# A packed table of expert and weight slot for the routed tiles, and token placement one round later

**Trace summary.** The page is one execution under the profiler, slowest core; times in us unless marked ns, Lnnn a source line. Parts: engine busy times, 40 slices in busy tenths (PEclk is TensorE's granted clock), DMA queues, the critical chain, the costliest instruction groups (busy, mean ns, idle before and its releaser), DMA issues. The chain is left out here.

```text
span 3335.4 us, 60575 instructions
## 1 busy us (share of the span) xinstructions
PE 2854.0 (86%) x17738; PEld 2505.9 (75%) x17800; DVE 2097.9 (63%) x5092; ACT 1673.4 (50%) x4311; POOL 1613.2 (48%) x1890
## 2 busy tenths in 40 slices
PE   5999999987677717999999998699999998767771
PEld 4888888876677716888888887588888887667771
DVE  6555555556455567887888886655555554745555
ACT  4555555544433305676666765555555554433330
POOL 2535344443570676676676765223232322357067
PEclk9999999999999968999999999799999999889995
DMA  3424243112561421000000000100000000256143
GB/s 131 160 80 149 94 142 101 56 64 97 187 219 58 142 77 36 1 20 8 17 11 7 14 1 1 39 1 14 14 14 14 13 1 2 96 192 218 55 139 101
DMA packets 149678, 232.39 MB, mean 70 GB/s; under 512 B 17586, under 2 KB 123699, under 8 KB 142963
## 3 DMA queue, kind: packets, MB, share of 16 engines
q1 hardware_dynamic: 91936, 113.57, 10.1%
q0 software_dynamic: 25312, 85.55, 8.3%
q10 hardware_dynamic: 32114, 29.24, 2.6%
HBM read 134.20 MB, written 94.11 MB: 68 GB/s over the span
## 5 line engine op out<-in xcount | busy, mean ns | idle before, releaser
L575 POOL TENSOR_TENSOR f2at_e<-f2at_e,f2at_rden 128x512 f32<-128x512 f32 (+3 forms) x256 | 176.3, 720 | 477.1 <-DVE f2at_rden L1019 477.1
L575 POOL TENSOR_TENSOR f1at_e<-f1at_e,f1at_rden 128x512 f32<-128x512 f32 (+3 forms) x256 | 176.3, 718 | 369.1 <-DVE f1at_rden L1019 361.0
L575 POOL TENSOR_TENSOR aa_e<-aa_e,aa_rden 128x512 f32<-128x512 f32 (+3 forms) x256 | 214.1, 864 | 138.4 <-DVE aa_rden L1026 138.4
L848 ACT ACTIVATE f1at_e<-f1at_s_ps,f1at_nmax 128x512 f32<-128x512 f32 (+3 forms) x256 | 132.7, 525 | 126.4 <-DVE f1at_nmax L993 126.4
L848 ACT ACTIVATE f2at_e<-f2at_s_ps,f2at_nmax 128x512 f32<-128x512 f32 (+3 forms) x256 | 132.7, 525 | 126.2 <-DVE f2at_nmax L993 126.2
L993 DVE TENSOR_REDUCE f1at_nmax<-f1at_s_ps 128x1 f32<-128x512 f32 (+3 forms) x256 | 113.2, 483 | 101.3 <-PE f1at_s_ps L701 101.3
L993 DVE TENSOR_REDUCE f2at_nmax<-f2at_s_ps 128x1 f32<-128x512 f32 (+3 forms) x256 | 113.1, 483 | 100.0 <-PE f2at_s_ps L701 99.9
L1010 DVE CUSTOM_DVE_ANT_0 aa_e<-aa_s_ps,block_mask 128x384 f32<-128x384 f32 (+3 forms) x256 | 120.5, 490 | 72.4 <-PE aa_s_ps L86 64.6
L1036 DVE TENSOR_TENSOR f2at_pt_lo<-f2at_t_ps,f2at_pt_hi 128x384 fp32r<-128x384 f32 (+1 forms) x192 | 103.7, 595 | 96.3 <-ACT f2at_pt_hi L866 96.3
L1036 DVE TENSOR_TENSOR f1at_pt_lo<-f1at_t_ps,f1at_pt_hi 128x384 fp32r<-128x384 f32 (+1 forms) x192 | 103.6, 595 | 96.2 <-ACT f1at_pt_hi L866 96.2
L972 DVE SCALAR_TENSOR_TENSOR aa_relu_z<-aa_exp_z,aa_relu_z 128x512 f32<-128x512 f32 x128 | 155.1, 1212 | 6.2 <-ACT aa_relu_z L837 6.2
(11 more groups left out here) (538 smaller groups left out, 11690.5 us busy)
## 6 DMA issues: line engine op xcount, KB each, us to landing
yrows<-f1at_zero SPq DMA_DIRECT2D x21, 1792.0 KB, 8.9
wsplit<-f1at_split_cut POOLq DMA_DIRECT2D x16, 1088.0 KB
f1m_ws<-wsplit SPq DMA_DIRECT2D x16, 1088.0 KB, 7.4
f2m_ws<-wsplit SPq DMA_DIRECT2D x16, 1088.0 KB, 7.4
yrows<-f1m_yo ACTq DMA_DIRECT2D x111, 128.0 KB
yrows<-f2m_yo ACTq DMA_DIRECT2D x111, 128.0 KB
f1at_split_raw<-wraw_in POOLq DMA_DIRECT2D x18, 608.0 KB, 6.3
wshared<-f1at_split_cut POOLq DMA_DIRECT2D x2, 1088.0 KB
```

What stands on the lines that cost most here:

```text
L575: last = pool.tensor_tensor(w, w, rden[:, n % 2, int(linear), i:i + 1].to_broadcast([P, WIDTH[i]]), ALU.mult)
L848: last = act.activation(e[:, buf, E_AT[i]:E_AT[i] + WIDTH[i]], s_ps[:, (SU * n + unit) % S_BANKS, start:start + WIDTH[i]], ACT.Exp, bias=n ...
```

**Starting point.**

- time before: 3333.77 us, median of 3 (3333.26 to 3341.24)
- profiled execution: its time, its span: 3336.94 us, 3335.4 us
- PE busy, share of the span: 2854.0 us, 86%
- DVE, ACT, POOL busy: 63%, 50%, 48%
- transposes of h (L1562), first and last start, layer 1: 878.1 and 1179.7 us
- transposes of h (L1562), first and last start, layer 2: 2960.6 and 3262.4 us
- PE busy, granted clock from 878 to 1182 us: 240.31 us, 1.00
- PE busy, granted clock from 2895 to 2948 us: 36.19 us, 0.87
- ACT and POOL busy from 2895 to 2948 us: 29.59 and 18.49 us

**Computes.**

```python
x = x + 0.5 * _L0_ffn_ref(_layernorm(x), ...)
x = x + _L0_attn_ref(_layernorm(x), ...)
x = x + 0.5 * _L0_ffn_ref(_layernorm(x), ...)

# in _L0_ffn_ref (E, K, I = 16, 6, 176; SI = 352), after its attention:
h = rmsnorm(x, ln2_w)
t = h.reshape(-1, d)
probs = jax.nn.softmax(t @ gate_w.T, axis=-1)
topv, topi = jax.lax.top_k(probs, K)
topv = topv / jnp.sum(topv, axis=-1, keepdims=True)
cw = jnp.zeros((T, E), t.dtype).at[jnp.arange(T)[:, None], topi].add(topv)
g = jnp.einsum('td,eid->eti', t, eg_w)
u = jnp.einsum('td,eid->eti', t, eu_w)
routed = jnp.einsum('eti,edi,te->td', silu(g) * u, ed_w, cw)
shared = silu(t @ sg_w.T) * (t @ su_w.T) @ sd_w.T
out = x + (routed + shared).reshape(b, s, d)
```

**Modification.** One table of 37 words takes the place of the two tables of 111. A word holds three tiles, eight bits each: 16 times the expert, plus the slot, plus 1. PE loads a word every third round and takes the fields out with shifts and masks on registers. `w_ready` now counts 16 per expert, so that the field itself can be the value waited for. DVE makes the table with three more operations and one less. In the dispatch PE places the two token tiles of a round in the round after it, and the last two after the last `shared_down`.

```diff
             def confirm(e):
                 sp.wait_ge(w_in[e % 4], 16 * (e // 4 + 1))
-                sp.sem_inc(w_ready, 1)
+                sp.sem_inc(w_ready, 16)
...
-            def up(i, e1, slot):
-                pe.wait_ge(w_ready, e1)
+            def up(i, ready, slot):
+                pe.wait_ge(w_ready, ready)
...
-                if t >= PLACE_AFTER:
-                    place_tokens(2 * (t - PLACE_AFTER))
-                    place_tokens(2 * (t - PLACE_AFTER) + 1)
+                if t > PLACE_AFTER:
+                    place_tokens(2 * (t - PLACE_AFTER) - 2)
+                    place_tokens(2 * (t - PLACE_AFTER) - 1)
             shared_down(TILES - 1)
-            pe.wait_ge(experts_ready, 5)
+            place_tokens(TILES - 2)
+            place_tokens(TILES - 1)
+            pe.wait_ge(experts_ready, 4)
...
-            where = {}
+            where, held = {}, []
             turn_z(0)
             for i in range(SLOT_TILES + 3):
                 if i < SLOT_TILES:
-                    e1 = pe.value_load(expert1[0:1, i:i + 1], min_val=1, max_val=EXPERTS)
-                    where[i] = pe.value_load(w_slot[0:1, 0, i:i + 1], min_val=0, max_val=W_SLOTS - 1)
+                    if i % PACKED == 0:
+                        n = i // PACKED
+                        held = [pe.value_load(packed[0:1, n:n + 1], min_val=65793, max_val=(1 << 24) - 1)]
+                    ready = (held[0] >> (8 * (i % PACKED))) & 255
+                    where[i] = nc.s_assert_within(
+                        (ready & 15) - 1, 0, W_SLOTS - 1,
+                        skip_runtime_bounds_check_because="tile_rows packs a slot below W_SLOTS, plus 1, in these bits")
...
-                    up(i, e1, where[i])
+                    up(i, ready, where[i])
...
             def tile_rows():
                 dve.wait_ge(table_turned, 1)
-                dve.tensor_scalar(expert1[:, :], table_ps[:, 0, 0:SLOT_TILES], float(EXPERTS - 1), 1.0, ALU.min,
-                                  ALU.add).then_inc(experts_ready, 1)
...
-                dve.tensor_tensor(w_slot[:, 0, :], w_slot_f[:, 0, :], w_slot_f[:, 1, :], ALU.add).then_inc(experts_ready, 1)
+                done(dve.scalar_tensor_tensor(out=w_slot_f[:, 2, :], in0=w_slot_f[:, 0, :], scalar=17.0,
+                                              in1=w_slot_f[:, 1, :], op0=ALU.mult, op1=ALU.add))
+                settled()
+                field = w_slot_f[:, 2, :].rearrange("o (n k) -> o k n", k=PACKED)
+                done(dve.scalar_tensor_tensor(out=packed_f[:, 0, :], in0=field[:, 2, :], scalar=256.0,
+                                              in1=field[:, 1, :], op0=ALU.mult, op1=ALU.add))
+                settled()
+                done(dve.scalar_tensor_tensor(out=packed_f[:, 1, :], in0=packed_f[:, 0, :], scalar=256.0,
+                                              in1=field[:, 0, :], op0=ALU.mult, op1=ALU.add))
+                settled()
+                dve.tensor_scalar(packed[:, :], packed_f[:, 1, :], 65793.0, None, ALU.add).then_inc(experts_ready, 1)
```

More of the change, by code:

```diff
@@ L48 @@
 ZG, YO, HOT, LANDED = 56, 4, 4, 16
-W_SLOTS = 10
+W_SLOTS, PACKED = 10, 3
 RING = TILES + ZG
@@ L1237, in moe_phase @@
         table = sb("table", [P, 2])
-        expert1 = sb("expert1", [1, SLOT_TILES], I32)
+        packed = sb("packed", [1, SLOT_TILES // PACKED], I32)
         y_tile = sb("y_tile", [1, SLOT_TILES], I32)
         tile_end = sb("tile_end", [1, EXPERTS], I32)
-        w_slot = sb("w_slot", [1, 2, SLOT_TILES], I32)
-        w_slot_f = sb("w_slot_f", [1, 2, SLOT_TILES])
+        w_slot_f = sb("w_slot_f", [1, 3, SLOT_TILES])
+        packed_f = sb("packed_f", [1, 2, SLOT_TILES // PACKED])
         rows = sb("rows", [P, SLOT_TILES], I32)
@@ L1380, in _ @@
             sp.wait_ge(rows_ready, 1)
-            sp.wait_ge(experts_ready, 5)
+            sp.wait_ge(experts_ready, 4)
             for e in range(RESIDENT_FIRST, EXPERTS):
@@ L1446, in _ @@
             pool.wait_ge(y_rows_ready, 1)
-            pool.wait_ge(experts_ready, 5)
+            pool.wait_ge(experts_ready, 4)
             for k in range(TOPK):
@@ L1713, in _ @@
                     name_tokens(2 * (t - PLACE_AFTER))
-            act.wait_ge(experts_ready, 5)
+            act.wait_ge(experts_ready, 4)
             act.sem_inc(stored_tiles, 1)
@@ L1899, in y_shifts @@
             def y_shifts():
-                dve.wait_ge(experts_ready, 5)
+                dve.wait_ge(experts_ready, 4)
                 done(dve.tensor_tensor(shift[:, :], shift[:, :], e_row, ALU.add))
```

**Forecast.** Two stretches of each of two expert layers, PE's routed rounds and the dispatch, were taken to set the time: 3334 less 72 us (36 a layer, routed) less 20 us (dispatch) gives 3242 us, range 3200 to 3292.

**Outcome.** New time over old: 0.9497, so faster.

The changed kernel takes 3168.69 us, median of 3 (3164.67 to 3171.88), against 3333.77 us before: ratio 0.9497, 95% interval [0.9471, 0.9524], 165 us less. The profiled execution has a span of 3167.1 us, 168.3 us shorter than before. Four marks in the two traces cut the difference into stretches: the first transpose of z in an expert layer (L1586), the row table that ends the dispatch (DVE writes `rows`), Pool's first release of the way back (the first L1452), and the end.

What follows compares the result with a forecast made beforehand.

Steps and rivals of the forecast that it cites:

- three terms of the sum: Savings per layer: 32 us from routed rounds before Pool's gathers, 4 us from the held gather, 10 us from the dispatch.
- The wait for DVE's product is a coincidence; the loads are what holds PE.: Routed stage, ahead of h's first transpose: two register loads, not DVE's product, leave PE idle 0.59 us per round.
- 0.40 of the 0.59 us of idle time go in each round.: Routed stage, PE: one load in three rounds plus shifts and masks saves 0.40 us per round of about 2.73 us.
- Nothing else is full at 2.3 us a round.: Routed stage: no engine other than PE is full at a round of 2.3 us.
- Only the rounds ahead of Pool's first fetch count; its 96 gathers, and one gather that is held while DVE does its adds, set the rest.: Way back: only some 80 rounds before Pool's gathers move the end, 32 us a layer; the held gather adds 4 us.
- The hold: Pool's gather held 26.22 us during DVE's adds: about ten fewer gathers landed by then, hold 4 us shorter per layer.
- The dispatch gains 1.4 us in seven rounds, 10 us a layer.: Dispatch: placing tokens a round later ends PE's waits for ACT's tables, saving 10 us a layer, 20 in all.
- DVE's further small steps cost under 1 us.: DVE's three further small steps cost under 1 us.
- The rival, that shifts and masks would cost more than the loads: Routed stage: register arithmetic delays PE 0.2 us more per round, dispatch gains only 10 us: 3356 us; chance of slower 0.06.

**Why the prediction was wrong.**

Forecast were 3242 us (3200 to 3292); measured were 3168.69. The direction and the places were right, and three terms of the sum were too small, above all that of the routed stage: it was put at 0.40 us a round, and 0.74 us went.

The main cause of the outcome is what PE's instruction stream carried per tile: two register loads with two range checks each. With the packed table alone, which cuts them to a third of a load and two thirds of a check, the kernel took 3208.43 us, 0.963 of the time before, and the routed rounds went from 2.74 to 2.00 us. Taking away two of the four checks gave 2.48 us per round; loading the packed word for every tile, one load and two checks, 2.31 us; moving the loads behind another group of matmuls without making them fewer left 2.68 us. The costs add up, 0.13 us a check and at least 0.17 us a load (about 0.31 by an estimate from the same runs), and moving them gave back only 0.06 us. Putting the placement of tokens one round later, in the dispatch, brought 34 us more by itself.

Point by point:

- "The wait for DVE's product is a coincidence; the loads are what holds PE." Right, except that the checks behind each load hold PE as well. In the changed kernel PE starts the transposes of h before DVE's product begins, and with the loads moved the gap moved with them, and the named releaser changed.
- "0.40 of the 0.59 us of idle time go in each round." This step failed, by size. The 0.19 us left over were to pay for the load of every third round and for the shifts and masks, and no run shows such a rest: in the changed kernel the rounds without a load make room for the one with it. 0.74 us went: all of the printed idle time and 0.15 us more, which the records count as busy, because a recorded matmul lasts 0.28 us where the next can start 0.12 us behind it. Up to the point where Pool may begin to fetch results back, that is 111.7 us over both layers, where the sum had 64.
- "Nothing else is full at 2.3 us a round." Right, and at 2.00 us no other engine is full either: DVE is busy in 173.09 of 220.20 us. PE's own matmuls then set the round, as far as the runs show: they follow one another at 0.12 to 0.24 us from start to start, the distances that the slower kernels have outside their gaps. PE's busy share (218.74 of 220.20 us) does not show it by itself, since with the word loaded for every tile PE counts as busy in 250.16 of 254.30 us while each round is 0.31 us longer.
- "Only the rounds ahead of Pool's first fetch count; its 96 gathers, and one gather that is held while DVE does its adds, set the rest." Right as a mechanism. After that point the layers gained only 7.3 and 8.1 us, though 30-odd rounds there were 0.74 us shorter too. The hold was to shrink by 4 us a layer; it went from 26.22 to 18.30 us, since the rounds shortened nearly twice as much as assumed: 53 gathers came before the held one in layer 2, where it had been 72, so 19 fewer, and ten fewer were forecast.
- "The dispatch gains 1.4 us in seven rounds, 10 us a layer." Too small. A round went from 6.4 to 4.01 us, 2.4 us, and the later placement alone brought 34 us, ratio 0.9897 [0.9881, 0.9914]. ACT's work was put at about 4.5 us a round; it repeats every 4.01 us with 0.21 us of idle time. PE waited for ACT's tables 1.73 and 0.37 us a round, and ACT waited 1.68 and 0.82 us for products that stood behind the placement in PE's queue; of all these waits 0.21 us a round are left.
- "DVE's further small steps cost under 1 us." No cost shows at the end: at the same granted clock, 0.96, the dispatch took 100.8 us with the packed table alone and 100.6 us before. On DVE itself the added steps took 0.27, 0.20 and 1.30 us in layer 2.
- The rival, that shifts and masks would cost more than the loads, fell. With them and one load per tile the round was still 0.17 us shorter than with two loads, both with two checks.

The Trainium skill, page "Advanced Engine Details and Errata", section "Sequencer Loop", says that control instructions are executed in the sequencer's microcode, and that other engine instructions can be read and queued while it executes. For the loads and checks here the traces don't agree with the second part: the transposes behind them, which use nothing that is loaded, came late, and one bounded load in every round instead of every third made the round 2.31 us instead of 2.00. Whether loads and checks are such control instructions no run shows. The section "Control Flow Timing" of the same page puts a compare-and-branch at about 108 ns; a range check measured about 130 ns here, and whether it is such a branch no run here shows.

**What to carry to other kernels.**

Where an engine takes addresses or wait values from memory, count the loads and their range checks per round as work of that engine: here a tile's worth of them made PE 0.74 us late in each round of 2.74 us, and fewer of them helped where moving them hardly did. Pack values into one word, and drop a check where the data can't leave its range. Before believing a named releaser, ask whether the program's wait is for that instance at all, and measure gaps from start to start.

**What the runs showed of the hardware.**

- A range check on a register costs PE's stream about 0.13 us (two fewer: 2.74 to 2.48 us per round), a load from SBUF at least 0.17 us, and about 0.31 us by the estimate from the four kernels in which loads and checks differ (2.74, 2.48, 2.31 and 2.19 us per round). By the same estimate the shifts and masks of a tile cost about 0.14 us. Their sum counted, and hardly their place.
- Where PE's stream was slower than its matmuls on the whole, matmuls ahead of the loads hid next to nothing: six of them, 0.16 us apart, ahead of two loads and four checks gave back 0.06 us (2.74 to 2.68 us).
- Where it was faster on the whole, PE's stream got far enough ahead to hide a load and two checks in every third round: rounds of 2.00 us, while the same load and checks in every round made them 2.31 us.
- The first 0.16 us of a gap behind the last matmul of `down` are not in the idle column, and with the word loaded for every tile 0.29 us stood ahead of `up` in the round shown with no idle time printed.
